# Own stage's products regrouped, x's first part normalised by tiles, exponentials ordered by row tiles: a macaron layer on 8 cores

## The chip, the cores and the metric

One Trainium2 chip, one program on all 8 cores, one execution at a time. No core talks to another: each computes 256 of the 2048 rows of the output and reads what it needs itself. The metric is the device time of the slowest core in microseconds; the median over the runs counts. A profiled execution shows the span of a core, from its first to its last instruction.

TensorE (PE in the rows, its weight loads PEld) multiplies, VectorE (DVE) and ScalarE (ACT) work elementwise, GpSimd (POOL) helps, SyncE (SP) issues transfers. Each engine works through a list of its own in the order in which it was written; engines wait for one another on semaphores alone.

## The reference

```python
x = x + 0.5 * ffn(layernorm(x))      # (2, 1024, 128)
x = x + attn(layernorm(x))
x = x + 0.5 * ffn(layernorm(x))

# ffn: 4 experts, 128 -> 512 -> 128, the 2 of highest logit gated by a softmax
logits = xf @ wr + br
topk_vals, topk_idx = jax.lax.top_k(logits, 2)
gates = jax.nn.softmax(topk_vals, axis=-1)
h = jax.nn.gelu(einsum('nd,edh->enh', xf, w1) + b1, approximate=False)
y = einsum('enh,ehd->end', h, w2) + b2
c = einsum('eh,ehd->ed', gelu(b1), w2) + b2
out = einsum('nk,nkd->nd', gates, y_sel - c_sel + c.sum(0))

# attn: queries, keys and values are x itself
probs = softmax(x @ x.T / sqrt(128))
vacuum_mask = probs < 0.01
vac_sum = where(vacuum_mask, probs, 0).sum(-1)
sparse = where(vacuum_mask, 0, probs); sparse /= sparse.sum(-1) + 1e-9
out = sparse @ x + 0.01 * (broadcast(vac_sum) @ W.T)
```

## The kernel before

A core holds the 1024 tokens of its batch as eight tiles of 128 rows, its own two (row tile 0 and 1) first. The first feed-forward runs over all eight tiles, since every one of them is a key of the attention; attention and the second feed-forward run over the two own tiles.

**The start.** x comes in three parts, X_PARTS: part 0 is tiles 0 and 1, part 1 tiles 2 and 3, part 2 tiles 4 to 7. For a part VectorE makes statistics and aggregates them (L913, L918), GpSimd raises the variance to -1/2 (`rstd`, L872), VectorE normalises (L924), TensorE transposes (`x_T`, L500), ScalarE copies the transposes rounded to the high part (`x_hi`, L682), and VectorE subtracts it for the low part (`x_lo`, L945). TensorE runs eleven products over zeros (`warm_up`, L598) ahead of the first transposes. w1's first expert comes in two quarters, each rounded by ScalarE (L682) and split by VectorE (L951).

**The first feed-forward** is cut into units (0 to 31) of 512 columns. `up(u)` multiplies w1 by the tokens in three products each, high by high (L407), low by high (L410), high by low (L413), ScalarE applies gelu, and `down(u)` multiplies by w2, three units later (LAG). Unit 0 and 1 need part 0 alone, unit 2 is the first that needs part 1. The order on TensorE is written out by hand.

**The attention.** The keys stand in three parts: four tiles, two, and the last two (END), each normalised and transposed into aT. `scores(c, q)` multiplies row tile q by key part c, `exp(c, q)` on ScalarE makes the exponentials with their row sums (L767). VectorE forms the threshold of a row tile from the sums (L1140), then masks (`keep`, L1147), in pieces; TensorE transposes each piece (`kept_T`, L576), ScalarE copies it (`keptT_copy`, L682), TensorE multiplies by the values (`attend`, L586). VectorE adds the vacuum term (`attention_vacuum`, L1175) and the result (`attention_out`, L1182) to x, takes the statistics and normalises the own tile.

**The own stage** is units 32 to 39 over 256 columns, two for each expert. The first three (`own_ups`, L427) are multiplied for row tile 0 alone as soon as it is transposed, and for row tile 1 later, in plain f32; the rest go through `up` in three products. `rows_down` (L448) multiplies gelu's result by w2, in f32. `own_logits` (L520) feeds the router, whose gates VectorE needs ahead of the final sums (L1102).

## Time and profile before

| | |
|---|---|
| runs shown | 91.53, 91.72 (median), 91.90 us |
| profiled execution | 91.9 us, span 90.1 us (core 3); others 89.1 to 89.7 us |
| granted clock of TensorE | 1.00 on all cores |
| busy, of the span | PE 94%, DVE 73%, ACT 65%, POOL 23% |
| chain that ended last | PE 77%, DVE 7%, DMA 5%, issue 4%, ACT 2% |

The times are device times of the whole execution; the trace's clock begins at a core's first instruction, so 1.8 us of the profiled time lie outside its span. All moments below are microseconds of that trace clock. A row's duration runs to the end of its last instruction, and successive instructions of an engine overlap at their ends: the distance between two starts says what one costs, the duration when its result is out.

### The profile page before, as it was taken

The page shows a single profiled execution, that of the slowest core. Times are in us where ns is not written, and L with a number is a line of the kernel's source. Part 1 is how long each engine was busy: PE and PEld are TensorE (multiplying, and loading weights), DVE is VectorE, ACT ScalarE, POOL GpSimd, SP SyncE. Part 2 cuts the span into 40 slices and gives each one's busy share as a digit, 9 for nine tenths or more (in the row PEclk, how much of TensorE's full clock was granted, in tenths as well). Part 3 has the DMA queues.
Part 4 walks back from the last instruction along what each step waited for, and adds up shares of the span by engine and source line. Part 5 has one row for each costly group of instructions (what it writes and reads, how often), then busy time and mean ns, then how long its engine had stood idle before and what let it go on. Part 6 is the DMA issues. An engine that isn't in the chain of part 4 may idle for free.

```text
span 90.1 us, 1511 instructions; the slowest of 8 cores (89.1 to 90.1 us)
## 1 busy us (share of the span) xinstructions
PE 84.4 (94%) x498; PEld 71.7 (80%) x498; DVE 65.5 (73%) x225; ACT 58.7 (65%) x127; POOL 20.5 (23%) x33
## 2 busy tenths in 40 slices
PE   3979999999999999999999999999999997999990
PEld 3746998866888788878788899994789977999980
DVE  2436718979999896969998978987199762794241
ACT  0711998796789669686868654928865756776400
POOL 5123180550000097552250004034000210000000
PEclk9999999999999999999999999999999999999999
DMA  1989920002920002920000000000000000000001
GB/s 49 191 228 323 316 94 0 0 7 76 309 91 4 0 7 58 320 87 0 0 0 7 0 0 0 0 0 0 0 11 0 0 0 0 0 7 0 0 0 58
DMA packets 2719, 5.05 MB, mean 56 GB/s; under 512 B 536, under 2 KB 1432, under 8 KB 2456
## 3 DMA queue, kind: packets, MB, share of 16 engines
q1 hardware_dynamic: 2136, 4.56, 17.4%
q10 hardware_dynamic: 576, 0.41, 1.5%
q8 instruction: 4, 0.07, 0.3%
q14 instruction: 3, 0.02, 0.1%
HBM read 4.80 MB, written 0.16 MB: 55 GB/s over the span
## 4 chain that ended last, share of the span: by engine, by line
PE 77%; DVE 7%; DMA 5%; issue 4%; ACT 2%; POOLq 1%; POOL 1%; SPq 0%; DVEq 0%
PE y_ps L448 11%; PE h_ps L413 10%; PE h_ps L407 10%; PE h_ps L410 10%; PE y_ps L487 7%; PE y_ps L489 6%; PE y_ps L488 6%; DMA X<-data 5%; PE y_ps L484 4%; DVE kept L1147 3%; PE h_ps L569 2%; PE h_ps L427 2%; ACT expS L767 1%; PE prep_ps L500 1%; PE prep_ps L513 1%
## 5 line engine op out<-in xcount | busy, mean ns | idle before, releaser
L1040 DVE TENSOR_TENSOR h_lo<-h_ps,h_hi 128x512 fp32r<-128x512 f32 x24 | 16.4, 683 | 1.7 <-ACT h_ps L705 1.3
L701 ACT ACTIVATE h_hi<-h_ps,w_in_sb 128x512 fp32r<-128x512 f32 x19 | 13.1, 691 | 6.3 <-PE h_ps L413 6.2
L705 ACT ACTIVATE h_ps<-h_ps,w_in_sb 128x512 f32<-128x512 f32 x24 | 15.8, 658 | 0.8 <-PE h_ps L413 0.8
L407 PE MATMUL h_ps<-xT_hi,w_hi 128*128 128x512 f32 (+1 forms) x40 | 14.8, 370 | 0.0
L413 PE MATMUL h_ps<-xT_lo,w_hi 128*128 128x512 f32 (+1 forms) x40 | 14.3, 356 | 0.0
L410 PE MATMUL h_ps<-xT_hi,w_lo 128*128 128x512 f32 (+1 forms) x40 | 13.9, 348 | 0.0
L705 ACT ACTIVATE h_full<-h_ps,w_in_sb 128x256 f32<-128x256 f32 x26 | 10.9, 481 | 4.4 <-PE h_ps L413 4.4
L448 PE MATMUL y_ps<-w_raw,h_full 128*128 128x128 f32 x88 | 11.1, 275 | 0.0
L448 PEld LDWEIGHTS y_ps<-w_raw,h_full 128*128 128x128 f32 x88 | 10.5, 191 | 0.0
L487 PE MATMUL y_ps<-h_hi,w_lo 128*128 128x512 f32 x24 | 9.9, 412 | 0.2 <-issue 0.2
L488 PE MATMUL y_ps<-h_lo,w_hi 128*128 128x512 f32 x24 | 9.5, 395 | 0.0
L489 PE MATMUL y_ps<-h_hi,w_hi 128*128 128x512 f32 x24 | 9.5, 395 | 0.0
L413 PEld LDWEIGHTS h_ps<-xT_lo,w_hi 128*128 128x128 f32 x40 | 7.5, 187 | 1.8 <-DVE xT_lo L945 0.7
L407 PEld LDWEIGHTS h_ps<-xT_hi,w_hi 128*128 128x128 f32 x40 | 7.5, 188 | 1.6 <-ACT xT_hi L682 0.4
L410 PEld LDWEIGHTS h_ps<-xT_hi,w_lo 128*128 128x128 f32 x40 | 7.5, 189 | 1.2
L854 POOL TENSOR_TENSOR w_lo<-w_in_sb,w_hi 128x512 fp32r<-128x512 f32 x3 | 3.9, 1285 | 16.6 <-DVE y_sum L1054 12.5
L872 POOL TENSOR_TENSOR ffn_rstd<-ffn_mean_var,neg_half 128x2 f32<-128x2 f32 (+2 forms) x5 | 3.7, 735 | 15.1 <-DVE ffn_mean_var L918 15.1
L598 PE MATMUL h_ps<-warm 128*128 128x512 f32 x13 | 5.4, 583 | 1.5 <-DVE warm L1191 1.5
L1102 DVE SCALAR_TENSOR_TENSOR X<-y_ps,row_gates,X 128x128 f32<-128x128 f32 x11 | 3.4, 343 | 4.2 <-PE y_ps L448 3.9
L859 POOL TENSOR_TENSOR w_lo<-w_raw,w_hi 128x512 fp32r<-128x512 f32 x4 | 5.1, 1285 | 3.9 <-DVE ffn_normed L924 3.5
L872 POOL TENSOR_TENSOR att_rstd<-att_mean_var,neg_half 128x1 f32<-128x1 f32 (+2 forms) x4 | 2.8, 705 | 12.4 <-DVE att_mean_var L918 12.4
L598 PEld LDWEIGHTS h_ps<-warm 128*128 128x128 f32 x13 | 3.8, 306 | 2.3 <-DVE warm L1191 1.5
(159 smaller groups left out, 168.0 us busy)
## 6 DMA issues: line engine op xcount, KB each, us to landing
gate_all<-gate_dram SPq DMA_DIRECT2D x2, 1024.0 KB, 6.0
w_raw<-data SPq DMA_DIRECT2D x4, 256.0 KB, 7.8
w_in_sb<-data SPq DMA_DIRECT2D x3, 256.0 KB, 8.1
X<-data SPq DMA_DIRECT2D x2, 128.0 KB, 3.6
X<-data SPq DMA_DIRECT2D x1, 256.0 KB, 7.6
w_in_sb<-data ACTq DMA_DIRECT2D x1, 136.0 KB, 4.9
w_in_sb<-data ACTq DMA_DIRECT2D x1, 128.0 KB, 2.8
const_in<-data ACTq DMA_DIRECT2D x1, 70.0 KB, 6.2
```

Of the source, the lines that this page charges most:

```text
L407: mm(ps, hi, hi_x, start=True, stop=False)
L410: mm(ps, lo, hi_x, start=False, stop=False)
L413: last = mm(ps, hi, lo_x, start=False, stop=True)
L448: last = mm(rows_ps(share, t), h_full[:, u % NBUF, i * n + t * P:i * n + (t + 1) * P], w2_raw[:, k, :], start=(k % HT == 0 and (t == 0 or ...
L487: mm(ps, w2_lo[:, k, :], hi, start=start, stop=False)
L488: mm(ps, w2_hi[:, k, :], lo, start=False, stop=False)
L489: last = mm(ps, w2_hi[:, k, :], hi, start=False, stop=stop)
L598: mm(h_ps[:, NBUF - 1, :], warm[:, 0:P], warm[:], start=True, stop=True)
L701: nc.scalar.activation(h_hi[:, b, cols], h_ps[:, b, cols], ACT.Gelu, bias=b1_col[:, k:k + 1])
L705: last = nc.scalar.activation(full[:, b, cols], h_ps[:, b, cols], ACT.Gelu, bias=b1_col[:, k:k + 1])
L872: gp.tensor_tensor(norm.rstd[:, t], norm.mean_var[:, t, 1], neg_half[:, t], ALU.pow).then_inc(norm.rstd_done, 1)
L1040: ve.tensor_tensor(h_lo[:, b, :], h_ps[:, b, :], h_hi[:, b, :], ALU.subtract).then_inc(h_lo_done, 1)
```

## The change

The order of work is changed on four engines, and GpSimd takes the reciprocal roots of x's part 0 in two instructions of a column each. No product, exponential or sum of the computation is more or less; there are three warm products fewer.

```diff
-    WARM_FOR_MASK, WARM_FOR_COPY = 5, 2
+    WARM_FOR_MASK, WARM_FOR_COPY = 2, 2
...
-        EXP_ORDER = [(0, 0), (0, 1), (1, 0), (END, 0), (1, 1), (END, 1)]
+        EXP_ORDER = [(c, q) for q in range(OT) for c in range(NPART)]
...
                 for i, k in enumerate(ks):
+                    if u == 1 and i == 1:
+                        x_T(1)
...
             up(0)
-            x_T(1)
             up(1)
...
             own_ups(0)
+            rows_bank_free(OWN_SHARE)
+            pe.wait_ge(own_gelu, 1)
+            rows_down(OWN_FIRST[0], range(OT - 1))
             x_T(OWN_PART + 1)
-            rows_bank_free(OWN_SHARE)
-            for u in OWN_FIRST:
-                pe.wait_ge(own_gelu, u - FFN1_UNITS + 1)
-                rows_down(u, range(OT - 1))
+            pe.wait_ge(own_gelu, 2)
+            rows_down(OWN_FIRST[1], range(OT - 1))
             own_logits()
             own_ups(1)
-            for u in range(FFN1_UNITS, len(UNITS)):
-                if OWN_EARLY <= u - FFN1_UNITS + LAG and u + LAG < len(UNITS):
-                    up(u + LAG)
-                if u in OWN_FIRST:
-                    pe.wait_ge(h_gelu, u + 1)
-                    rows_down(u, range(OT - 1, OT))
-                else:
-                    down(u)
+            up(FFN1_UNITS + OWN_EARLY)
+            for u in OWN_FIRST:
+                pe.wait_ge(h_gelu, u + 1)
+                rows_down(u, range(OT - 1, OT))
+            down(FFN1_UNITS + OWN_EARLY - 1)
+            for u in range(FFN1_UNITS + OWN_EARLY + 1, len(UNITS) - 1):
+                up(u)
+            for u in range(FFN1_UNITS + OWN_EARLY, len(UNITS) - LAG):
+                down(u)
+            up(len(UNITS) - 1)
+            for u in range(len(UNITS) - LAG, len(UNITS)):
+                down(u)
...
             w1_first_hi(0)
+            x_hi(0)
             w1_first_hi(1)
-            x_hi(0)
             x_hi(1)
...
-            exp(0, 1)
             aT_copy(END)
             exp(1, 0)
             exp(END, 0)
+            exp(0, 1)
             exp(1, 1)
+            keptT_copy(0, 0)
             exp(END, 1)
...
-            rstd(ffn_norm, 1, *X_PARTS[0])
-            rstd(ffn_norm, 2, *X_PARTS[1])
+            for t in range(OT):
+                rstd(ffn_norm, t + 1, t, 1)
+            rstd(ffn_norm, 3, *X_PARTS[1])
...
-            part_stats(0)
+            dve.wait_ge(x_in[0], 16)
+            for t in range(OT):
+                norm_stats(ffn_norm, t, 1)
+                norm_var(ffn_norm, t, 1, t)
             w1_first_lo(0)
-            dve.wait_ge(x_in[1], 16)
-            norm_stats(ffn_norm, *X_PARTS[1])
-            normalise(ffn_norm, ffn_normed, 1, *X_PARTS[0])
-            norm_var(ffn_norm, *X_PARTS[1], X_PARTS[1][0])
+            for t in range(OT):
+                normalise(ffn_norm, ffn_normed, t + 1, t, 1)
+            x_lo(0)
+            part_stats(1)
             w1_first_lo(1)
-            x_lo(0)
-            normalise(ffn_norm, ffn_normed, 2, *X_PARTS[1])
+            normalise(ffn_norm, ffn_normed, 3, *X_PARTS[1])
...
-            for t in range(OT):
-                tile = PARTS[END][0] + t
-                residual_by_rows(LAST_ROW_SHARE, [t])
-                dve.wait_ge(*((tile_added, 2) if t == 0 else (gated, OWN_SHARE)))
-                norm_stats(att_norm, tile, 1)
-                if t == 0:
-                    shift_of_norm()
-                norm_var(att_norm, tile, 1, tile)
+            end_tile = PARTS[END][0]
+            residual_by_rows(LAST_ROW_SHARE, [0])
+            dve.wait_ge(tile_added, 2)
+            norm_stats(att_norm, end_tile, 1)
+            residual_by_rows(LAST_ROW_SHARE, [1])
+            norm_var(att_norm, end_tile, 1, end_tile)
+            shift_of_norm()
+            dve.wait_ge(gated, OWN_SHARE)
+            norm_stats(att_norm, end_tile + 1, 1)
+            norm_var(att_norm, end_tile + 1, 1, end_tile + 1)
...
+            full_sum(0)
             threshold(1)
-            full_sum(0)
             keep(1, 0)
+            keep(1, 1)
             kept_sums(0)
             attention_vacuum(0)
-            keep(1, 1)
             full_sum(1)
             attention_out(0)
             own_norm_start(0)
             kept_sums(1)
...
+            attention_vacuum(1)
             first_own_copy()
-            attention_vacuum(1)
             attention_out(1)
```

VectorE at the start, from the first statistics of x to the low half of part 1. Before:

```order
L913 BN_STATS ffn_stats<-X 128x6 x2
L918 BN_AGGR ffn_mean_var<-ffn_stats 128x2 x2
L951 TENSOR_TENSOR w_lo<-w_in_sb,w_hi 128x256
L913 BN_STATS ffn_stats<-X 128x6 x2
L924 TENSOR_SCALAR ffn_normed<-X,ffn_mean_var,ffn_rstd 128x128 x2
L918 BN_AGGR ffn_mean_var<-ffn_stats 128x2 x2
L951 TENSOR_TENSOR w_lo<-w_in_sb,w_hi 128x256
L945 TENSOR_TENSOR xT_lo<-prep_ps,xT_hi 128x256
L924 TENSOR_SCALAR ffn_normed<-X,ffn_mean_var,ffn_rstd 128x128 x2
L945 TENSOR_TENSOR xT_lo<-y_ps,xT_hi 128x256
```

After:

```order
L923 BN_STATS ffn_stats<-X 128x6
L928 BN_AGGR ffn_mean_var<-ffn_stats 128x2
L923 BN_STATS ffn_stats<-X 128x6
L928 BN_AGGR ffn_mean_var<-ffn_stats 128x2
L961 TENSOR_TENSOR w_lo<-w_in_sb,w_hi 128x256
L934 TENSOR_SCALAR ffn_normed<-X,ffn_mean_var,ffn_rstd 128x128 x2
L955 TENSOR_TENSOR xT_lo<-prep_ps,xT_hi 128x256
L923 BN_STATS ffn_stats<-X 128x6 x2
L928 BN_AGGR ffn_mean_var<-ffn_stats 128x2 x2
L961 TENSOR_TENSOR w_lo<-w_in_sb,w_hi 128x256
L934 TENSOR_SCALAR ffn_normed<-X,ffn_mean_var,ffn_rstd 128x128 x2
L955 TENSOR_TENSOR xT_lo<-y_ps,xT_hi 128x256
```

Part 1's statistics and aggregation (the second pair of each) moved from ahead of the first normalising to behind part 0's low half (`xT_lo<-prep_ps`), and w1's second split behind them.

ScalarE in the attention, from the first exponential on; expS over h_ps, y_ps and prep_ps are scores, aT the keys' copies, keptT those of kept columns. Before:

```order
L767 ACTIVATE expS,Z_part<-h_ps 128x512
L682 ACTIVATE aT<-y_ps 128x256
L767 ACTIVATE expS,Z_part<-h_ps 128x512
L682 ACTIVATE aT<-y_ps 128x256
L767 ACTIVATE expS,Z_part<-h_ps 128x256
L767 ACTIVATE expS,Z_part<-y_ps 128x256
L767 ACTIVATE expS,Z_part<-h_ps 128x256
L767 ACTIVATE expS,Z_part<-prep_ps 128x256
L682 ACTIVATE keptT<-h_ps 128x256 x2
L682 ACTIVATE keptT<-h_ps 128x512 x2
L682 ACTIVATE keptT<-y_ps 128x512
```

After:

```order
L774 ACTIVATE expS,Z_part<-h_ps 128x512
L689 ACTIVATE aT<-y_ps 128x256 x2
L774 ACTIVATE expS,Z_part<-h_ps 128x256
L774 ACTIVATE expS,Z_part<-y_ps 128x256
L774 ACTIVATE expS,Z_part<-h_ps 128x512
L774 ACTIVATE expS,Z_part<-h_ps 128x256
L689 ACTIVATE keptT<-h_ps 128x256
L774 ACTIVATE expS,Z_part<-prep_ps 128x256
L689 ACTIVATE keptT<-h_ps 128x256
L689 ACTIVATE keptT<-h_ps 128x512 x2
L689 ACTIVATE keptT<-y_ps 128x512
```

The second exponential of 512 columns (row tile 1's first) moved behind both keys' copies and the rest of row tile 0, and the first copy of kept columns ahead of row tile 1's last exponential (`expS,Z_part<-prep_ps`).

TensorE between the own products' two halves; y_ps<-ident,ffn_normed is row tile 1's transpose. Before:

```order
L427 MATMUL h_ps<-own_xT,w_in_sb 128x128 x6
L500 MATMUL y_ps<-ident,ffn_normed 128x128
L448 MATMUL y_ps<-w_raw,h_full 128x128 x4
L520 MATMUL prep_ps<-const_in,own_xT 128x4 x2
L427 MATMUL h_ps<-own_xT,w_in_sb 128x128 x6
```

After:

```order
L429 MATMUL h_ps<-own_xT,w_in_sb 128x128 x6
L450 MATMUL y_ps<-w_raw,h_full 128x128 x2
L502 MATMUL y_ps<-ident,ffn_normed 128x128
L450 MATMUL y_ps<-w_raw,h_full 128x128 x2
L522 MATMUL prep_ps<-const_in,own_xT 128x4 x2
L429 MATMUL h_ps<-own_xT,w_in_sb 128x128 x6
```

Two of the four f32 products by w2 (`y_ps<-w_raw,h_full`) moved from behind the transpose to ahead of it.

## Rows read from the trace of the kernel before

**Rows 1.** Windows view, core 3: busy us (instructions) PE, PEld, DVE, ACT, POOL; clock; DMA.

```profile
18.00:50.00 32.00, 31.80 (x147) 25.51 (x146) 28.99 (x73) 24.89 (x42) 10.24 (x9) 1.00 0.21 68
```

**Rows 2.** Timeline, core 3, start: start us, duration, engine, line, operation, tiles, [idle, releaser].

```profile
5.93 0.49 DVE L913 BATCH_NORM_STATS2 ffn_stats<-X 128x6 f32<-128x128 f32 x2 [1.50 <-DMA X<-data]
...
6.33 0.59 DVE L924 TENSOR_SCALAR ffn_normed<-X,ffn_mean_var,ffn_rstd 128x128 f32<-128x128 f32 x2
...
6.81 0.50 PE L500 MATMUL prep_ps<-ident,ffn_normed 128*128 128x128 f32 x2 [0.62 <-DVE ffn_normed L924]
...
10.12 0.38 PE L413 MATMUL h_ps<-xT_lo,w_hi 128*128 128x256 f32 x1
```

**Rows 3.** Timeline of core 5, from the first statistics to unit 2.

```profile
3.70 0.49 DVE L913 BATCH_NORM_STATS2 ffn_stats<-X 128x6 f32<-128x128 f32 x2 [2.21 <-DMA X<-data]
...
4.10 0.31 DVE L918 BATCH_NORM_AGGREGATE ffn_mean_var<-ffn_stats 128x2 f32<-128x9 f32 x2
...
4.50 0.79 POOL L872 TENSOR_TENSOR ffn_rstd<-ffn_mean_var,neg_half 128x2 f32<-128x2 f32 x1 [2.43 <-DVE ffn_mean_var L918]
...
5.33 0.60 DVE L924 TENSOR_SCALAR ffn_normed<-X,ffn_mean_var,ffn_rstd 128x128 f32<-128x128 f32 x2 [0.21 <-POOL ffn_rstd L872]
...
6.31 0.63 PE L500 MATMUL prep_ps<-ident,ffn_normed 128*128 128x128 f32 x2
...
6.98 0.39 ACT L682 ACTIVATE xT_hi<-prep_ps 128x256 fp32r<-128x256 f32 x1 [1.25 <-PE prep_ps L500]
...
7.40 0.43 DVE L945 TENSOR_TENSOR xT_lo<-prep_ps,xT_hi 128x256 fp32r<-128x256 f32 x1 [0.99 <-ACT xT_hi L682]
...
7.74 0.59 DVE L924 TENSOR_SCALAR ffn_normed<-X,ffn_mean_var,ffn_rstd 128x128 f32<-128x128 f32 x2
...
8.88 0.39 ACT L682 ACTIVATE xT_hi<-y_ps 128x256 fp32r<-128x256 f32 x1 [1.52 <-PE y_ps L500]
...
9.78 0.39 PE L413 MATMUL h_ps<-xT_lo,w_hi 128*128 128x256 f32 x1
```

**Rows 4.** Timeline of core 3, attention: last key tiles, thresholds, masks, output of row tile 0.

```profile
61.20 0.55 POOL L872 TENSOR_TENSOR att_rstd<-att_mean_var,neg_half 128x1 f32<-128x1 f32 x1 [0.38 <-DVE att_mean_var L918]
...
62.58 0.35 DVE L924 TENSOR_SCALAR aN<-X,att_mean_var,att_rstd 128x128 f32<-128x128 f32 x1 [0.45 <-POOL att_rstd L872]
...
64.57 0.38 ACT L767 ACTIVATE expS<-y_ps 128x256 f32<-128x256 f32 x1 [0.31 <-PE y_ps L569]
...
66.96 0.21 DVE L1140 TENSOR_SCALAR Z_thresh<-Z_part,Z_early 128x1 f32<-128x1 f32 x1
...
67.35 0.73 DVE L1147 SCALAR_TENSOR_TENSOR kept<-expS,Z_thresh 128x512 f32<-128x512 f32 x1
...
68.66 0.35 DVE L1175 SCALAR_TENSOR_TENSOR X<-w_sum_all,vac_share,X 128x128 f32<-128x128 f32 x1
...
70.00 0.35 DVE L1182 SCALAR_TENSOR_TENSOR X<-y_ps,inv_den,X 128x128 f32<-128x128 f32 x1
```

**Rows 5.** Timeline of core 3, own stage up to the second half of its products.

```profile
72.34 0.29 DVE L930 COPY own_xT<-y_ps 128x128 f32<-128x128 f32 x1 [0.42 <-PE y_ps L500]
...
72.92 0.35 DVE L1182 SCALAR_TENSOR_TENSOR X<-prep_ps,inv_den,X 128x128 f32<-128x128 f32 x1
...
74.89 0.33 PE L500 MATMUL y_ps<-ident,ffn_normed 128*128 128x128 f32 x1 [0.60 <-DVE ffn_normed L924]
...
75.25 0.28 ACT L682 ACTIVATE own_xT<-y_ps 128x128 f32<-128x128 f32 x1 [0.68 <-PE y_ps L500]
...
75.85 0.53 PEld L520 LDWEIGHTS prep_ps<-const_in,own_xT 128*128 128x128 f32 x4
...
76.32 1.58 PE L427 MATMUL h_ps<-own_xT,w_in_sb 128*128 128x128 f32 x12
```

**Rows 6.** Timeline of core 3, the last products of the own stage.

```profile
81.58 0.37 PE L407 MATMUL h_ps<-own_hi,w_hi 128*128 128x256 f32 x1
...
83.97 3.73 PE L448 MATMUL y_ps<-w_raw,h_full 128*128 128x128 f32 x32
```

More of the change, by code:

```diff
@@ L823, in _ @@
             exp(END, 0)
+            exp(0, 1)
             exp(1, 1)
+            keptT_copy(0, 0)
             exp(END, 1)
-            for q in range(OT):
-                for i in range(len(PIECES[q])):
-                    keptT_copy(q, i)
+            keptT_copy(0, 1)
+            keptT_copy(0, 2)
+            for i in range(len(PIECES[1])):
+                keptT_copy(1, i)
             load_gelu_table()
@@ L885, in _ @@
             gp.memset(wr_parts[:, 2 * E:LOGIT_W].bitcast(F32), 0.0).then_inc(wr_zero, 1)
-            rstd(ffn_norm, 1, *X_PARTS[0])
-            rstd(ffn_norm, 2, *X_PARTS[1])
+            for t in range(OT):
+                rstd(ffn_norm, t + 1, t, 1)
+            rstd(ffn_norm, 3, *X_PARTS[1])
             w1_split_lo(1)
-            rstd(ffn_norm, 3, *X_PARTS[2])
+            rstd(ffn_norm, 4, *X_PARTS[2])
             pool.wait_ge(ffn_norm.y_done, NT)
@@ L904, in _ @@
             for part in range(OWN_PART, len(X_PARTS)):
-                rstd(ffn_norm, part + 1, *X_PARTS[part])
+                rstd(ffn_norm, part + 2, *X_PARTS[part])
         @block.vector
@@ L1220, in _ @@
             router_choice(0)
-            normalise(ffn_norm, ffn_normed, 3, *X_PARTS[2])
+            normalise(ffn_norm, ffn_normed, 4, *X_PARTS[2])
             for u in range(FFN1_UNITS):
@@ L1304, in _ @@
             kept_sums(1)
-            normalise(ffn_norm, ffn_normed, OWN_PART + 1, 0, 1)
+            normalise(ffn_norm, ffn_normed, OWN_PART + 2, 0, 1)
+            attention_vacuum(1)
             first_own_copy()
-            attention_vacuum(1)
             attention_out(1)
             own_norm_start(1)
-            normalise(ffn_norm, ffn_normed, OWN_PART + 2, 1, 1)
+            normalise(ffn_norm, ffn_normed, OWN_PART + 3, 1, 1)
             x_lo(OWN_PART)
```

## The prediction

> **What bounds the kernel now.** I read the windows by stage first. Between 18 and 50 us TensorE is busy 31.80 of 32 us at a granted clock of 1.00, the upper of its two levels [rows 1]. The reader is to see two things there: that stretch has no slack in which an earlier stage's loss could be made up, and what the change does must be sought outside it, at the start (0 to 10 us), in the attention (60 to 72 us) and in the own stage (72 to 88 us). Each microsecond that the start takes longer is a microsecond at the end.
>
> The start is read per core, as the time counts the slowest one. Core 3 is slowest in this execution, and for a reason that core 5 doesn't share: x's second part lands late, so VectorE begins its statistics only at 5.93 us, and only behind them normalises the first part, at 6.33; TensorE stands idle for 0.62 us ahead of the transposes at 6.81 [rows 2]. On core 5 the second part was early and the transposes at 6.31 wait for nothing: the warm-up products end only then [rows 3]. I measure the start by the moment from which TensorE has no more gap: the first L413 of unit 2, which needs the low part of x's second part: 10.12 on core 3, 9.78 on core 5 [rows 2, 3]. Core 5's figure is the floor of this start, which may be why the quickest of the three runs shown was 91.53.
>
> In the attention the timeline shows a chain that hops between engines: the last key tile is normalised at 62.58 after a wait for GpSimd, the last exponential of row tile 0 runs at 64.57, row tile 0's output is added at 70.00 [rows 4]. Then the own stage: TensorE is idle for 0.60 us ahead of the transpose at 74.89, and from 76.32 it runs products without a gap to the end [rows 5, 6].
>
> **The start: a loss.** The first part's statistics, scales and normalising go by tiles ahead of everything of the second part. That can bring the first transposes to the end of the warm-up, and no further; core 5 is there already, at 6.31 [rows 3]. GpSimd now raises two single columns in place of one pair; each took 0.55 us where one stands alone [rows 4], the pair 0.79 [rows 3], so 0.3 us more, hidden beneath the warm-up (from 3.70 the second scale is out by about 5.4, ahead of 6.31). What pays is the second part. Its statistics stood ahead of the first part's low half; now they stand behind it, and that half waits for ScalarE's copy of the transposes. With core 5's own distances [rows 3]: copy 6.98; low half 7.40; statistics 0.34 later (as L924 follows there at 7.74), 7.74; aggregation 0.40 later (3.70 to 4.10), 8.14; GpSimd 0.40 later (4.10 to 4.50), 8.54; normalising 0.83 later (4.50 to 5.33), 9.37, its 0.60 over at 9.97; transposes over 0.39 later (6.33 + 0.59 = 6.92 to 6.81 + 0.50 = 7.31 on core 3 [rows 2]), 10.36; copy 0.04 later (6.31 + 0.63 to 6.98), 10.40; first L413 of unit 2 0.90 later (8.88 to 9.78), 11.30. w1's second quarter is now rounded on ScalarE behind the first copy, near 7.3 to 7.7, and split on VectorE near 8.4 to 8.8, in the shadow of GpSimd's power for the second part; unit 1's second product waits some 0.2 us for that, which is nothing while the part behind it is later still. Unit 1's other products run while TensorE waits anyway, so moving the transposes into unit 1 costs nothing. ScalarE's first gelu waits behind the second copy and shifts with it. Core 5 loses 1.52; the slowest core goes from 10.12 to 11.30: **+1.18**. Low end: where the clock rises early the warm-up ends sooner; core 3's array was free at 6.81 - 0.62 = 6.19, a tenth ahead of core 5's 6.31, with transposes of 0.50 in place of 0.63, so 11.30 - 0.12 - 0.13 = 11.05, +0.93. High end: +1.4, an estimate that adds 0.2 for a GpSimd or VectorE step taking longer beside others.
>
> **The attention: a gain.** On VectorE the second end tile's residual and statistics move ahead of the first's waits. Before, GpSimd's power for the first end tile ran from 61.20 for 0.55, then idled until the second [rows 4]; now both run back to back, and the first a tenth sooner, so the second ends near 62.20 and the normalising moves from 62.58 to about 62.24: -0.34. The first exponential of row tile 1 no longer stands ahead of the last key copy, so this goes through to the last exponential of row tile 0: 64.57 to 64.22, -0.35 (between -0.23, if only GpSimd's idle time goes, and -0.40). Row tile 1 gains nothing by that: its threshold stood at 66.96 because VectorE was busy [rows 4]; now its last exponential stands behind a copy of kept columns on ScalarE (an estimate: the copy comes some 1.85 us behind row tile 0's last exponential, which is what threshold, mask and transposes take, near 66.05, the exponential at 66.3, its sum out at 66.8), so the threshold comes at 66.9. Row tile 1's first mask follows 0.25 later, at 67.15 in place of 67.35, as row tile 0's sums now precede the threshold, and its second mask follows directly (0.67), ahead of row tile 0's vacuum term: 67.15 + 0.67 + (68.66 - 67.35 = 1.31) = 69.13 for that term, in place of 68.66. That is a delay of 0.47, and what covers it is the second mask, which VectorE did afterwards at a cost of as much. The output of row tile 0 comes behind the term's 0.35 and two small sums, at about 69.70 in place of 70.00: **-0.30**. The warm products cut from five to two stood in TensorE's wait for the first mask; no one waits for them.
>
> **The own stage: a gain.** Row tile 0's copy goes from 72.34 to 72.04. The 0.42 us that VectorE waits there for the transpose [rows 5] now holds row tile 1's vacuum term, 0.35 long, so row tile 1's output is added at 72.04 + 0.29 = 72.33 in place of 72.92, and its transpose moves by as much, from 74.89 to 74.30. Of the eight products between this transpose and the logits, four now lie in the gap ahead of it (they need the first gelu pair, out at about 73.7, and end at about 74.27; were that pair later than 73.8, the transpose queued behind them would wait as well). The logits then wait for the copy: 74.30 + 0.36 (74.89 to 75.25) + 0.28 + 0.05 = 74.99 in place of 75.85, the second half of the own products 0.47 later (75.85 to 76.32), 75.46 in place of 76.32: **-0.86**, the 0.30 included. Bounds: -0.43 (the rival below) to -1.0. From there TensorE has no gap, before or after: no gelu is late, as the last one waited for still comes a whole unit ahead.
>
> **The regrouped products.** Same products, four changes of operand type fewer (ten to six). From 81.58 to 83.97 twenty products and three changes take 2.39 us, 0.1195 each; the last 32 of one kind take 3.73, 0.1166 each [rows 6]. The difference is 0.06 us for three changes: **-0.06**, between 0 and -0.15.
>
> **Sum**: +1.18 - 0.86 - 0.06 = +0.26. On the profiled execution (span 90.1, time 91.9) that gives 90.36 + 1.8 = 92.16; I say **92.1**. This execution is the slowest of the three shown, and its late second part is part of the 10.12, so against the median of 91.72 it is +0.4 us, 0.45%, just inside what a measurement can tell from no change (about 0.5%, 0.46 us). Its own range, by the ends of the terms nearest to the values taken, is 91.8 to 92.4.
>
> **Rivals.**
> 1. Slower: row tile 1's last exponential is the new bound. ScalarE now puts the copy of row tile 0's first kept columns ahead of it, so if the normalising of the end tiles gains nothing, that copy stands at 66.4 as before, the exponential at 66.7, its sum at 67.2 and the threshold at 67.3 in place of 66.96. From there on row tile 0's output is no earlier than 70.0 and only the vacuum term in VectorE's wait and the split products remain: row tile 1's output 72.92 - 0.30, the transpose at about 74.7, the logits at 75.42, -0.43. It decides from a threshold later than 67.0. 1.18 - 0.43 - 0.06 = +0.69: 92.6. For it: ScalarE is in order. Against it: GpSimd's idle time at 61.75 is plain.
> 2. Slower: the clock. From about 8.9 to 11.3 TensorE would be idle for more than half of the time; at the lower level, about 3 us of products would cost some 1.5 us more: 93.6. Against it: core 3's gap of 0.62 and that of 0.60 at 74.3 left the products behind them at the upper level [rows 2, 5]. The Trainium skill (TensorE: Matmul & The Clock Gate, A second HAM failure mode) warns that short idle stretches between groups of matmuls can make the clock fall back and rise again; by it, the start's gaps and the warm products left out would both speak for this rival and its 93.6; no run shown here has such a fall.
> 3. Better: every core's warm-up ends early, the start costs +0.93, and the own stage's second half comes 1.0 sooner: 91.9 + 0.93 - 1.0 - 0.06 = 91.8. Faster by over 0.5% (91.26) takes 0.5 us more, which only row tile 1 could give, by a threshold that comes as much sooner as row tile 0's. For it: on core 3 the array was free at 6.19. Against it: with eight cores one that is late enough is likely, and the row of the threshold.
> That the engines don't do what the diff says is out: their programs stand in the new order.
>
> **Chances.** The sum as worked out 0.72, of which 0.45 within 0.5% and 0.27 above; rival 1 0.13; rival 2 0.05; rival 3 0.10, of which 0.07 faster and 0.03 within. Faster 0.07, same 0.48, slower 0.45. The range leaves out rival 2 and the far end of rival 3: 91.4 to 92.7.
>
> **What would show it.** Right: the first L413 of unit 2 near 11.3 on the slowest core, with the cores closer together there than before; VectorE's statistics of the second part directly behind its first low half; the last exponential of row tile 0 0.35 earlier in relation to unit 31; the own products' second half 0.8 to 0.9 earlier against the same mark. Wrong: a second part that is normalised ahead of 9 us, a threshold of row tile 1 later than 0.1 us against that mark, products of 128x256 that take over 0.2 us each, or gaps between products behind the second half.

## The result and the profile after

The changed kernel takes 92.20 us (median of six runs, 92.19 to 92.23); the kernel before, run beside it, 91.66. The ratio is 1.0055, with a 95% interval of 1.003 to 1.008: slower by half a per cent, at the edge of what a measurement can tell, where 92.1 was forecast. Ratios, and ranges of runs, leave out the runs that a slower state of the chip disturbed.

The profiled execution took 92.23 us, with a span of 90.4 us on core 3. Its page, cut to the span, TensorE, the granted clock and the chain of work that ended last:

```profile
span 90.4 us, 1506 instructions; the slowest of 8 cores (89.5 to 90.4 us)
...
PE 85.1 (94%) x495; PEld 72.1 (80%) x495; DVE 66.1 (73%) x225; ACT 58.5 (65%) x127; POOL 20.8 (23%) x34
...
PEclk9999999999999999999999999999999999999999
...
PE 83%; DVE 9%; ACT 2%; POOL 2%; issue 1%; DVEq 0%
```

Two things are to be seen. The chain before had 5% of DMA and 4% of issue in it and 77% of TensorE; now no transfer is on it, and TensorE has 83%, 6% of the span in the warm-up's line alone. And the six times lie within 0.04 us of each other, where those of before, in the same comparison, went from 91.5 to 91.9: in these executions the time no longer depended on when x's second part landed, only on what stands behind it. (Twelve repeats, below, were not all as close.)

The windows of core 3, to be laid beside [rows 1] (columns as there):

```profile
9.00:11.50 2.50, 1.93 (x11) 1.25 (x10) 1.28 (x6) 1.13 (x4) 0.31 (x1) 1.00 0.98 281
18.00:50.00 32.00, 31.77 (x149) 25.58 (x148) 29.18 (x73) 25.01 (x44) 11.42 (x9) 1.00 0.19 68
```

The long middle is as full as before, 31.77 us of 32. TensorE is idle for 0.57 of the 2.50 us from 9.00 on, and the granted clock reads 1.00, the upper level, there and behind. As that column reads 1.00 even over warm products that run at a lower rate (last section), the rows decide: from 11.50 on the products of 128x256 start 0.12 us apart, where the prediction's mark for a fall was over 0.2. The rival that lets the clock fall is out. The Trainium skill (TensorE: Matmul & The Clock Gate, A second HAM failure mode) warns of short idle stretches between groups of matmuls; this trace has such stretches and shows no fall.

**The start.** Timeline of core 3, to be laid beside [rows 2, 3]:

```profile
5.13 0.35 DVE L934 TENSOR_SCALAR ffn_normed<-X,ffn_mean_var,ffn_rstd 128x128 f32<-128x128 f32 x1 [0.17 <-POOL ffn_rstd L881]
...
6.31 0.63 PE L502 MATMUL prep_ps<-ident,ffn_normed 128*128 128x128 f32 x2
...
6.98 0.39 ACT L689 ACTIVATE xT_hi<-prep_ps 128x256 fp32r<-128x256 f32 x1 [3.02 <-PE prep_ps L502]
...
7.40 0.42 DVE L955 TENSOR_TENSOR xT_lo<-prep_ps,xT_hi 128x256 fp32r<-128x256 f32 x1 [1.92 <-ACT xT_hi L689]
...
7.74 0.48 DVE L923 BATCH_NORM_STATS2 ffn_stats<-X 128x6 f32<-128x128 f32 x2
...
8.53 0.78 POOL L881 TENSOR_TENSOR ffn_rstd<-ffn_mean_var,neg_half 128x2 f32<-128x2 f32 x1 [3.43 <-DVE ffn_mean_var L928]
...
9.34 0.60 DVE L934 TENSOR_SCALAR ffn_normed<-X,ffn_mean_var,ffn_rstd 128x128 f32<-128x128 f32 x2 [0.60 <-POOL ffn_rstd L881]
...
9.74 0.59 PE L502 MATMUL y_ps<-ident,ffn_normed 128*128 128x128 f32 x2 [0.44 <-DVE ffn_normed L934]
...
11.27 0.39 PE L415 MATMUL h_ps<-xT_lo,w_hi 128*128 128x256 f32 x1
...
11.50 0.28 PE L409 MATMUL h_ps<-xT_hi,w_hi 128*128 128x256 f32 x1
...
11.62 0.28 PE L412 MATMUL h_ps<-xT_hi,w_lo 128*128 128x256 f32 x1
...
11.73 0.28 PE L415 MATMUL h_ps<-xT_lo,w_hi 128*128 128x256 f32 x1
```

VectorE is done with the first part at 5.48 and then stands idle until 7.40 (its row says 1.92), since the next thing in its list is a low part that waits for TensorE and ScalarE. By then the second part was there, or nearly: its transfer, issued at about 1.2, took 4.3 us to land, which gives 5.5 as an estimate. Only behind it come the second part's statistics, at 7.74, and the path from there goes through GpSimd, VectorE, TensorE, ScalarE and VectorE again to the first low product of unit 2, at 11.27 in place of 10.12 on core 3 and 9.78 on core 5 before. Four cores (0, 3, 4 and 6) stand at 11.26 or 11.27; the others at 10.39 to 10.90. The transposes at 9.74 start after TensorE was idle for 0.44 us, released by VectorE's normalising: their new place inside unit 1 held nothing up here.

**The attention.** Timeline of core 3, to be laid beside [rows 4]. The scores of the middle keys, ahead of it, stand at 61.50 in place of 60.35; so 1.15 is taken off ahead of a comparison with before.

```profile
62.23 1.08 POOL L881 TENSOR_TENSOR att_rstd<-att_mean_var,neg_half 128x1 f32<-128x1 f32 x2 [0.26 <-DVE att_mean_var L928]
...
63.35 0.35 DVE L934 TENSOR_SCALAR aN<-X,att_mean_var,att_rstd 128x128 f32<-128x128 f32 x1 [0.18 <-POOL att_rstd L881]
...
65.31 0.39 ACT L774 ACTIVATE expS<-y_ps 128x256 f32<-128x256 f32 x1
...
67.44 0.38 ACT L774 ACTIVATE expS<-prep_ps 128x256 f32<-128x256 f32 x1
...
68.03 0.21 DVE L1150 TENSOR_SCALAR Z_thresh<-Z_part,Z_early 128x1 f32<-128x1 f32 x1
...
70.83 0.35 DVE L1192 SCALAR_TENSOR_TENSOR X<-y_ps,inv_den,X 128x128 f32<-128x128 f32 x1
```

GpSimd's two powers run back to back, and the last tile is normalised at 63.35 - 1.15 = 62.20, before 62.58. Row tile 0's last exponential is at 64.16, before 64.57; row tile 1's threshold at 66.88, before 66.96; row tile 0's output at 69.68, before 70.00.

**The own stage.** Timeline of core 3, to be laid beside [rows 5, 6]. A product in plain f32, other than a transpose, stands as two in the trace, so the two down products that moved ahead of the transpose are four in these rows. The row at 74.55 is the second gelu by itself, read in a narrower window.

```profile
72.68 0.34 DVE L1185 SCALAR_TENSOR_TENSOR X<-w_sum_all,vac_share,X 128x128 f32<-128x128 f32 x1
...
73.18 0.29 DVE L940 COPY own_xT<-y_ps 128x128 f32<-128x128 f32 x1 [0.16 <-PE y_ps L502]
73.51 0.35 DVE L1192 SCALAR_TENSOR_TENSOR X<-prep_ps,inv_den,X 128x128 f32<-128x128 f32 x1
...
74.28 1.15 ACT L725 ACTIVATE h_full<-h_ps,w_in_sb 128x128 f32<-128x128 f32 x4 [1.05 <-PE h_ps L429]
...
74.55 0.36 ACT L725 ACTIVATE h_full<-h_ps,w_in_sb 128x128 f32<-128x128 f32 x1
...
75.05 0.68 PE L450 MATMUL y_ps<-w_raw,h_full 128*128 128x128 f32 x4
75.08 0.35 DVE L934 TENSOR_SCALAR ffn_normed<-X,ffn_mean_var,ffn_rstd 128x128 f32<-128x128 f32 x1 [0.66 <-POOL ffn_rstd L881]
...
75.57 0.27 PE L502 MATMUL y_ps<-ident,ffn_normed 128*128 128x128 f32 x1
...
76.21 0.61 PE L522 MATMUL prep_ps<-const_in,own_xT 128*128 128x4 f32 x4
...
76.68 1.58 PE L429 MATMUL h_ps<-own_xT,w_in_sb 128*128 128x128 f32 x12
```

Row tile 1's vacuum term (72.68) now fills the wait ahead of the copy. Four down products start at 75.05 and the transpose comes behind them at 75.57, with no idle time ahead of it. The second half of the own products starts at 76.68 - 1.15 = 75.53, before 76.32: 0.79 gained. The last products end at 88.05, before at 87.70. So the trace's account is +1.15 - 0.79 - 0.01 = +0.35.

### The profile page after: what moved, and what is told of

Same layout as the page of the kernel before. It is cut to its first block, busy times and chain, and to the rows that moved or that the text cites. A ratio compares the mean times of both kernels' runs of the same rounds, so it can differ in the third digit from the quotient of the medians.

```text
span 90.4 us, 1506 instructions; the slowest of 8 cores (89.5 to 90.4 us)
## 1 busy us (share of the span) xinstructions
PE 85.1 (94%) x495; PEld 72.1 (80%) x495; DVE 66.1 (73%) x225; ACT 58.5 (65%) x127; POOL 20.8 (23%) x34
## 4 chain that ended last, share of the span: by engine, by line
PE 83%; DVE 9%; ACT 2%; POOL 2%; issue 1%; DVEq 0%
PE y_ps L450 11%; PE h_ps L415 10%; PE h_ps L409 9%; PE h_ps L412 9%; PE y_ps L489 7%; PE y_ps L491 6%; PE y_ps L490 6%; PE h_ps L600 6%; PE y_ps L486 4%; PE h_ps L429 3%; DVE kept L1157 3%; PE h_ps L571 3%; POOL ffn_rstd L881 2%; PE y_ps L502 1%; ACT expS L774 1%
## 5 line engine op out<-in xcount | busy, mean ns | idle before, releaser
L881 POOL TENSOR_TENSOR ffn_rstd<-ffn_mean_var,neg_half 128x1 f32<-128x1 f32 (+2 forms) x6 | 4.0, 668 | 16.0 <-DVE ffn_mean_var L928 16.0
L600 PE MATMUL h_ps<-warm 128*128 128x512 f32 x13 | 5.9, 625 | 1.5 <-DVE warm L1201 1.5
```

The costliest lines, as they stand in the source:

```text
L600: mm(h_ps[:, NBUF - 1, :], warm[:, 0:P], warm[:], start=True, stop=True)
L881: gp.tensor_tensor(norm.rstd[:, t], norm.mean_var[:, t, 1], neg_half[:, t], ALU.pow).then_inc(norm.rstd_done, 1)
```

## Experiments

Four questions: is the loss the start's alone, and the gain that of the other parts; what in the start loses; what the two halves of the own stage are worth; what bounds row tile 1. The kernel before, beside them, had medians of 91.58 us (beside the first four kernels: the base and those without regrouping, attention and own head), 91.58 (those with the old start, the new start alone, the mixed start and the late copy), 91.87 (the pair ahead and the two with nine warm products) and 91.67 (the one without the split). So kernels of different comparisons are best compared by their ratios too.

**Take one part out of the change.** The change itself once more, as the base:

> The changed kernel once more, as the mark for the three runs beside it, each of which takes one part of the change back. Both theories: 92.2 us, spread below 0.1, since nothing in its start depends on when x's second part lands.

Measured: 92.23 us, ratio 1.0049 [1.0015, 1.0084]. Nine of the twelve runs lie from 92.19 to 92.26; the others took 91.90, 92.52 and 92.94, so the spread was not below 0.1. In the slowest one core's span was 91.1 us, the next 90.4; that run was not profiled, so what still spreads them stays open.

Without the regrouped products:

```diff
-            up(FFN1_UNITS + OWN_EARLY)
-            for u in OWN_FIRST:
-                pe.wait_ge(h_gelu, u + 1)
-                rows_down(u, range(OT - 1, OT))
...
+            for u in range(FFN1_UNITS, len(UNITS)):
+                if OWN_EARLY <= u - FFN1_UNITS + LAG and u + LAG < len(UNITS):
+                    up(u + LAG)
...
```

> The changed kernel with the own stage's products in their old order (up and down in turn), all else changed. By the prediction's term four changes of operand type more cost 0.06 us: 92.26. Rival, read from the profile after (three changes there leave no gap longer than 0.02): nothing, 92.2.

Measured: 92.25 us, ratio 1.0053 [1.0025, 1.0081]. 0.02 apart from the base, under the 0.06 of the prediction, though the times alone hardly tell the two apart. The traces do: on this kernel's core 7, in the old order, the part from the first product behind the second half of the own products to the end takes 88.04 - 78.00 = 10.04 us, on core 3 of after 88.05 - 78.02 = 10.03. Fewer changes of operand type are worth next to nothing.

Without the edits to the attention (orders of exponentials, copies, masks and end tiles as before):

```diff
-        EXP_ORDER = [(c, q) for q in range(OT) for c in range(NPART)]
+        EXP_ORDER = [(0, 0), (0, 1), (1, 0), (END, 0), (1, 1), (END, 1)]
...
-            keptT_copy(0, 0)
             exp(END, 1)
...
-            keep(1, 1)
             kept_sums(0)
             attention_vacuum(0)
+            keep(1, 1)
```

> The changed kernel with the attention's edits taken back (order of exponentials, end tiles, masks and sums, five warm products), but with row tile 1's vacuum term ahead of the own copy, the split own products and the new start left in. Theory: row tile 0's output 0.30 later and everything behind it as well, 92.5. Rival, row tile 1's last exponential is the bound and the attention's edits give nothing: 92.2.

Measured: 92.54 us, ratio 1.0083 [1.0056, 1.0109]: the attention gives 0.31, and the rival that row tile 1's exponential takes it away falls.

Without the own head (vacuum term behind the copy, all eight down products behind the transpose):

```diff
-            rows_bank_free(OWN_SHARE)
-            pe.wait_ge(own_gelu, 1)
-            rows_down(OWN_FIRST[0], range(OT - 1))
             x_T(OWN_PART + 1)
...
-            attention_vacuum(1)
             first_own_copy()
+            attention_vacuum(1)
```

> The changed kernel with row tile 1's vacuum term behind the own copy again and the four products behind its transpose again, all else changed. Theory: row tile 1's output and transpose 0.25 later, and two products more behind the transpose, 0.48 in all: 92.7. Rival, the products just move and the gap stays: 92.45, the vacuum term's part alone.

Measured: 92.73 us, ratio 1.0097 [1.0064, 1.013]: 0.50.

With the vacuum term ahead, and only the down products behind the transpose again (the TensorE part of the diff above):

> After, but all eight down products of row tile 0's early units stand behind row tile 1's transpose again, as before; the vacuum term ahead of the copy is kept. This parts the 0.50 us of the own head in two. Theory: the transpose no longer queues behind four products that wait for the first gelu pair, so it comes 0.12 earlier (75.45 in place of 75.57 in the trace of after), the logits 0.96 behind it as before, 76.41 in place of 76.21: the split is worth 0.20 net, the vacuum term's place 0.30: 92.43 us, ratio 1.007. Rival A: the split pays nothing, as what it takes out of the transpose's wake it puts ahead of it: 92.23. Rival B: the split pays it all, and the vacuum term would have fitted elsewhere: 92.7.

Measured: 92.45 us, ratio 1.0069 [1.0044, 1.0095]. Timeline of this kernel's core 7, whose scores stand at 61.50 as on core 3 of after:

```profile
75.48 0.33 PE L502 MATMUL y_ps<-ident,ffn_normed 128*128 128x128 f32 x1 [0.35 <-DVE ffn_normed L933]
...
75.64 1.06 PE L450 MATMUL y_ps<-w_raw,h_full 128*128 128x128 f32 x8
...
76.54 0.51 PE L522 MATMUL prep_ps<-const_in,own_xT 128*128 128x4 f32 x4
...
76.91 1.36 PE L429 MATMUL h_ps<-own_xT,w_in_sb 128*128 128x128 f32 x10
```

The transpose comes 0.09 earlier than in after, when its input is ready and not behind four products; but then eight products stand in front of the logits, and the second half of the own products starts at 76.91 in place of 76.68. The split is worth 0.22 net by the times (0.23 in the traces), the vacuum term's place 0.28. This run stands in another comparison than the two beside it; by the ratios the two shares are 0.18 and 0.26.

**The start alone, and all but the start.** First, the old start in the changed kernel. Of the four engines' edits, those to VectorE:

```diff
...
+            part_stats(0)
             w1_first_lo(0)
-            for t in range(OT):
-                normalise(ffn_norm, ffn_normed, t + 1, t, 1)
-            x_lo(0)
-            part_stats(1)
+            dve.wait_ge(x_in[1], 16)
+            norm_stats(ffn_norm, *X_PARTS[1])
+            normalise(ffn_norm, ffn_normed, 1, *X_PARTS[0])
+            norm_var(ffn_norm, *X_PARTS[1], X_PARTS[1][0])
             w1_first_lo(1)
+            x_lo(0)
...
```

> All of the change but the new start (VectorE, ScalarE, GpSimd and TensorE take x's parts 0 and 1 as before; attention, own stage and regrouped products as after). Theory: the start costs the whole loss and nothing else does, and costs and gains add up, as TensorE has no slack in between: the two runs without attention and without the own head gave 0.31 and 0.50, regrouping 0.02, so this kernel stands 0.8 below before, 90.8 us, ratio 0.991. Rival: the gains of the later stages are only had because the start is late (a buffer or a transfer of w1 or w2 that comes when it comes): nothing or little of them is left with the old start, 91.3 to 91.6 us.

Measured: 91.07 us (90.25 to 91.46), ratio 0.9923 [0.9894, 0.9952]. Faster than before, as the theory says; 0.27 above its figure, though, and its runs lie over 1.2 us. The interval holds the theory's 0.991 and leaves out the rival's 91.3 or more (0.997). Where the scatter comes from, core 0 of its profiled execution shows, the slowest there by 0.5 us:

```profile
6.31 0.63 PE L500 MATMUL prep_ps<-ident,ffn_normed 128*128 128x128 f32 x2
...
7.20 0.42 ACT L688 ACTIVATE w_hi<-w_in_sb 128x256 fp32r<-128x256 f32 x1 [3.24 <-DMA w_in_sb<-data]
7.52 0.36 ACT L688 ACTIVATE xT_hi<-prep_ps 128x256 fp32r<-128x256 f32 x1
```

The transposes of x were there at 6.94. ScalarE was waiting for w1's second quarter, which stands ahead of them in its list and landed late. So the old start has two arrivals that may hold it, x's second part on VectorE and w1's second quarter on ScalarE; I had seen only the first.

The new start in the kernel before (the same edits the other way):

> The new start alone, the rest as before. Theory: the first low product of unit 2 comes near 11.27, as after, on every core that is late, and the end as much later as against before's own: 92.23 + 0.31 + 0.50 + 0.02 = 93.05 us, ratio about 1.016, with little scatter, as no core's start now depends on when x's second part lands. Rival: part of the start's delay is taken up on the way (the attention waits for something that isn't TensorE's products), so under 92.6 us.

Measured: 93.05 us (93.00 to 93.11), ratio 1.0153 [1.0131, 1.0174], within 0.01 of what the sum gives (93.06): the parts add up, and nothing on the way takes the start's delay up. On the slowest core the first low product of unit 2 is at 11.26, as in after.

**What in the start loses.** Of the new start only this is kept: the first part by tiles ahead of the second part's statistics. The low part, ScalarE's order and the second transposes are back in their old places:

```diff
-                    if u == 1 and i == 1:
-                        x_T(1)
...
             up(0)
+            x_T(1)
             up(1)
...
             w1_first_hi(0)
-            x_hi(0)
             w1_first_hi(1)
+            x_hi(0)
...
-            x_lo(0)
             part_stats(1)
             w1_first_lo(1)
+            x_lo(0)
```

> After, but VectorE takes the statistics of x's second part and w1's second low quarter ahead of the first low part again, ScalarE rounds w1's second quarter ahead of x's first high part, and x's second part is transposed ahead of unit 1, all as before; new remains only that the first part is normalised by tiles ahead of the second part's statistics. Theory: the loss is the statistics' place alone; the first transposes wait for the warm-up's end (6.2 to 6.3) and not for x's second part, the first low product of unit 2 comes at 9.8 on all cores as on core 5 of before, so the time is that of the old start in its best case: 90.7 us, ratio 0.990, its runs closer together than those with the old start. Rival: the two single powers on GpSimd and the later statistics of the second part (behind the two normalisings, near 5.7) push the second part itself back, 10.1 or later: no better than the old start, 90.9 to 91.2 us.

Measured: 90.74 us (90.69 to 90.80), ratio 0.9901 [0.988, 0.9922]. That is 1.45 us faster than the kernel with the late copy (below; 92.19), which was timed beside it and is as fast as the changed kernel. The five runs show none of the old start's scatter; but the latest core of the profiled one, core 2, is one whose w1 quarter was late (rounded at 6.70, the copy of x's transposes at 7.02). Timeline of its core 5, one of the late ones:

```profile
6.31 0.63 PE L500 MATMUL prep_ps<-ident,ffn_normed 128*128 128x128 f32 x2
...
8.46 0.38 PE L500 MATMUL y_ps<-ident,ffn_normed 128*128 128x128 f32 x2
...
9.77 0.39 PE L413 MATMUL h_ps<-xT_lo,w_hi 128*128 128x256 f32 x1
```

The same transposes of the first part at 6.31; those of the second part at 8.46 in place of 9.74.

Do the tiles matter, or the place alone? The old start with one line moved, the first part's pair normalised ahead of the wait:

```diff
+            normalise(ffn_norm, ffn_normed, 1, *X_PARTS[0])
             dve.wait_ge(x_in[1], 16)
             norm_stats(ffn_norm, *X_PARTS[1])
-            normalise(ffn_norm, ffn_normed, 1, *X_PARTS[0])
```

> The old start with attention, own stage and regrouped products as after, and one thing moved on VectorE: the first part is normalised ahead of the wait for x's second part and its statistics; GpSimd still raises the first part's pair in one instruction, and all else of the start is as before. Theory: going by tiles buys nothing, the place ahead of the wait is all: the pair is normalised by 5.6 us, ahead of the warm-up's end, so the time is that of the mixed start, 90.7 us, with as little scatter (0.1 to 0.2). Rival: the tiles matter (the first tile's transpose and scale come sooner by themselves): between the old start's 91.07 and 90.74, 90.9 or more.

Measured: 90.76 us (90.69 to 91.29), ratio 0.988 [0.9846, 0.9915]. Not told apart from the mixed start: the place is what counts, and the tiles buy nothing that shows. The scatter was not as small as expected, as two of the eight runs took over 91. The profiled one, 91.29, shows why: on its slowest core w1's second quarter was rounded only at 7.23 and the transposes copied behind it, at 7.56.

**What bounds the mixed start.** Nine warm products in place of eleven (`warm_up(9)`):

> The mixed start (first part by tiles ahead of the second part's statistics, all else of the start as before) with nine warm products ahead of the first transposes in place of eleven. Theory: on the late cores the end of the warm-up, 6.3 us, is the floor of the start; two products fewer are 0.86 at the lower clock, the transposes come near 5.7, as the first part is normalised then, and the copy of the transposes near 6.7 to 7.0, since ScalarE rounds w1's second quarter ahead of it, which lands up to 6.7: 90.3 to 90.7 us if the clock rises when it did. Rival: the clock rises later, as the array then waits for ScalarE after the transposes, and the first units run at the lower clock: above 90.74, 91 to 91.5 us.

Measured: 90.65 us (90.30 to 91.06), ratio 0.9873 [0.983, 0.9916]; one run more, left out of these, took 91.96, with one core 1.5 us behind the rest. Not told apart from the mixed start. The transposes come at 5.46 to 5.60 on all cores, but on the slowest ScalarE waits again for w1's second quarter (its rounding at 6.72, the copy of x's transposes only at 7.04). So, with nine warm products, what concerns x goes ahead of what concerns w1:

```diff
             w1_first_hi(0)
-            w1_first_hi(1)
             x_hi(0)
+            w1_first_hi(1)
...
             part_stats(1)
-            w1_first_lo(1)
             x_lo(0)
+            w1_first_lo(1)
```

> The mixed start with nine warm products, and on ScalarE and VectorE what concerns x's first part ahead of what concerns w1's second quarter (copy of the transposes ahead of the rounding, low part ahead of the split, the second part's statistics still ahead of both). Theory: the transposes near 5.7 are copied at once, 6.3, so unit 0 starts near 6.7 in place of 7.4 and the first low product of unit 2 near 9.1 in place of 9.8: 90.0 to 90.3 us if the clock rises when it did. Rival: as for the kernel with nine warm products, 91 to 91.5 us.

Measured: 90.50 us (90.26 to 90.76), ratio 0.9852 [0.9815, 0.989], above the 90.0 to 90.3 expected: the best of all by its median, 1.7 us under the changed kernel, though its interval overlaps that of the mixed start. All eight spans are 88.2 to 88.5 us. Timeline of its core 0:

```profile
5.46 0.84 PE L500 MATMUL prep_ps<-ident,ffn_normed 128*128 128x128 f32 x2
...
6.34 0.38 ACT L688 ACTIVATE xT_hi<-prep_ps 128x256 fp32r<-128x256 f32 x1 [2.12 <-PE prep_ps L500]
...
6.62 0.41 ACT L688 ACTIVATE w_hi<-w_in_sb 128x256 fp32r<-128x256 f32 x1
...
9.34 0.39 PE L413 MATMUL h_ps<-xT_lo,w_hi 128*128 128x256 f32 x1
```

9.34 is the latest of the eight cores (9.01 to 9.34); the mixed start's latest were 9.77 and 9.85. The first part came as expected (copied at 6.34), but the second pair of transposes took 0.58 us in place of the 0.38 of the mixed start, most of what my 9.1 missed.

**What bounds row tile 1.** The copy of row tile 0's first kept columns behind row tile 1's last exponential:

```diff
-            keptT_copy(0, 0)
             exp(END, 1)
+            keptT_copy(0, 0)
```

> After, but the copy of row tile 0's first kept columns stands behind row tile 1's last exponential on ScalarE and not ahead of it. Theory: the threshold of row tile 1 is held by VectorE (the first mask of row tile 0 and its sums stand ahead of it), so the exponential's 0.28 earlier is given back: 92.2 us, ratio 1.004 to 1.005, at most 0.06 less. Rival (that the exponential's place sets the threshold): 0.25 earlier for row tile 1's mask and output, 92.0 us.

Measured: 92.19 us, ratio 1.0053 [1.0028, 1.0079]. Timeline of its core 3, which had an early start (scores at 60.61, so 0.89 is to be added to compare with after):

```profile
65.72 0.39 ACT L774 ACTIVATE expS<-prep_ps 128x256 f32<-128x256 f32 x1
...
67.09 0.21 DVE L1150 TENSOR_SCALAR Z_thresh<-Z_part,Z_early 128x1 f32<-128x1 f32 x1
```

The exponential comes at 66.61 in place of 67.44, 0.83 earlier, and the threshold at 67.98 in place of 68.03. VectorE sets it; the exponential only just keeps ahead.

## Why the prediction was right, and where it was off

| Step (moments less 1.15 from the attention on) | forecast | measured |
|---|---|---|
| first low product of unit 2, slowest core | 11.30 | 11.27 |
| row tile 0's last exponential | 64.22 | 64.16 |
| row tile 1's threshold | 66.9 | 66.88 |
| row tile 0's output | 69.70 | 69.68 |
| row tile 0's copy, row tile 1's output | 72.04, 72.33 | 72.03, 72.36 |
| first gelu pair out | 73.7 | 73.76 |
| four down products behind it over (next start) | 74.27 | 74.42 (start 73.90) |
| transpose of row tile 1 | 74.30 | 74.42 |
| logits (weight load) | 74.99 | 75.06 |
| second half of the own products | 75.46 | 75.53 |
| regrouping | -0.06 | -0.01 in the trace, -0.02 in the times |

**The start** held in every step of its chain: core 5's distances, strung behind a low part that the statistics had been moved behind, gave 11.30. Its sign that the cores would stand closer together hardly came: 10.39 to 11.27, before 9.12 to 10.12. What it did not part is the two things that the new start does: normalising the first part ahead costs nothing, gives 0.33 us (91.07 to 90.74) and takes away the wait for x's second part; the order of everything behind that loses 1.45. Of its three moves (the statistics behind the low part, ScalarE's order, the second transposes inside unit 1) ScalarE's is no loss, as the quickest kernel has it too. No run took back one of the other two alone, but the rows speak for the first: VectorE idle for 1.92 us ahead of the low part, and the transposes waiting for VectorE and not for their turn on TensorE. The prediction also named x's second part as the one arrival that spreads the runs; the run with the old start shows w1's second quarter as another.

What the start costs depends on which execution of before stands beside it: +1.15 against the profiled one, one of the late ones, and 93.05 - 91.58 = +1.47 against the median. The prediction made its sum on the profiled execution, 92.16, and took 92.1; this is why it came out near the measured 92.20 while the difference from the median was larger than the sum.

**The attention** held: 0.31 of the times against 0.30. The first rival, that row tile 1's last exponential sets its threshold, fell with the run that moved the copy away from it: 0.83 earlier bought 0.05.

**The own stage** was mis-sized: -0.86 forecast, -0.79 in the trace, 0.31 + 0.50 = 0.81 in the times. The step is the one the prediction hung on the four products ahead of the transpose, which it had over at 74.27. The condition it named, a gelu pair later than 73.8, did not come about: the pair was out at 74.55 + 0.36 - 1.15 = 73.76. But the products started 0.14 behind it, at 73.90, for a reason that no row shows, and the transpose behind them came at 74.42 in place of 74.30. The run without the split shows both sides: without those products ahead the transpose comes 0.09 sooner (the other 0.03 is row tile 1's output, 72.36 for 72.33), and the whole is still 0.22 slower.

**The regrouping** was mis-sized, too, -0.06 forecast and -0.01 in the trace: the step that failed is the price of a change of operand type, taken as the difference between a mixed stretch and the last 32 products, 0.06 for three changes. Timeline of core 3 of before around the start of that stretch (81.58 [rows 6]), and the summary of the last 32 (duration in ns: least, median, most):

```profile
80.77 1.06 PE L448 MATMUL y_ps<-w_raw,h_full 128*128 128x128 f32 x8
...
81.79 0.28 PE L410 MATMUL h_ps<-own_hi,w_lo 128*128 128x256 f32 x1
...
81.91 0.28 PE L413 MATMUL h_ps<-own_lo,w_hi 128*128 128x256 f32 x1
```

```profile
L448 PE MATMUL y_ps<-w_raw,h_full x32: 272/275/275, 84.0 to 87.4; 128*128 128x128 f32 x32
```

The first rounded product behind a block of f32 products does hold its successor back, by 0.09: from 81.58 to 81.79 it is 0.21, then 0.12. But the block ahead of it gives nearly as much back: its eight products take 0.81 to the next start, where the last 32, (3.73 - 0.28) / 31 = 0.111 apart, would need 0.89 for eight. The prediction's stretch begins with such a dear product and leaves out the block before it, and its 3.73 holds the end of the last product as well, so the two rates were not measured alike. Over the whole part, from the first product behind the second half of the own products to the end of the last one, the two kernels take 87.70 - 77.66 = 10.04 and 88.05 - 78.02 = 10.03 us.

**The other rivals.** The clock did not fall, as the products behind the start's gaps show. The better case, in which every core's warm-up ends early, needs eight early cores at once: in each profiled execution of a kernel with eleven warm products at least one stood at 6.2 or later; one run of the base in twelve took 91.90, with no core over 90.1 us, and may have been such a case; it was not profiled.

## What to carry to other kernels

An instruction that waits for nothing must not stand behind one that waits for a chain through other engines: here statistics of data that had landed waited 1.9 us behind a low part. Of a reordering that moves several things at once, try each move alone: moving one line of the start gained 0.3 of the 0.6 us that the start gave in all (91.07 to 90.50), while the rest of the rewrite lost 1.45 us. And where a kernel's time is that of the slowest of eight cores, list for each engine which late arrivals stand ahead of work that could go on; here the runs were 1.2, then 0.6 us apart as x's second part was taken out of the way (median 91.07 to 90.76), and 0.8, then 0.5 as w1's second quarter was (90.65 to 90.50, a step within the noise).

## What had not been expected

The warm products of the start run at two rates. Rows of core 3 of after, first the timeline from 2.90 on, then the summary of their line (duration in ns: least, median, most), and the same summary of core 7:

```profile
2.90 3.62 PE L600 MATMUL h_ps<-warm 128*128 128x512 f32 x8
```

```profile
L600 PE MATMUL h_ps<-warm x12: 628/628/793, 1.5 to 6.6; 128*128 128x512 f32 x12
```

```profile
L600 PE MATMUL h_ps<-warm x13: 395/628/792, 1.5 to 6.1; 128*128 128x512 f32 x13
```

On core 3, (3.62 - 0.63) / 7 = 0.427 us lie between two starts from 2.90 on; on core 7 the last ones take 395 ns in place of 628, and its first transposes come at 5.69 in place of 6.31. The column of the granted clock reads 1.00, the upper level, from the first microsecond on every core, so the prediction's "the clock rises early" can't be read from it; the durations show it. The Trainium skill (TensorE: Matmul & The Clock Gate, Wait — 56ns, not 53.3ns?) gives 426.7 ns between starts of 512 columns at 1.2 GHz, which is the distance seen here. Why some cores change their rate earlier than others, no run here shows. In every profiled execution with eleven warm products one or more of the eight cores had its first transposes at 6.2 us or later, so where nothing else came later, the latest warm-up set the floor of the start; with nine they came at 5.2 to 5.6.
